# Five token-wise stages between two attentions as one program over four chunks of tokens

### What is the reference?

```python
x = x + attn_a0(norm(x))      # 16 heads of 8, rotary, softmax over the tokens
x = x + moe(norm(x))          # below
x = x + attn_b0(norm(x))      # below
x = x + moe(norm(x))          # the same weights
x = x + recurrence(norm(x))   # below
x = x + lora_ffn(norm(x))     # below
x = x + attn_b1(norm(x))      # 16 heads of 8, linear bias, softmax over the tokens
x = x + lora_ffn(norm(x))     # the same weights

def moe(x):           # 8 experts, 4 of width 128 and 4 of 256; all are computed for all tokens
    probs = sigmoid(x @ router.T)              # the two largest of each token, divided by their sum
    return sum(share[:, e] * (relu(x @ w1[e]) ** 2 @ w2[e]) for e in range(8))

def attn_b0(x):       # a second norm with eps 1e-6, scale and bias; 16 heads of 64
    # attends, causally, over the batch axis of length 2: token s of sequence 1 sees token s of
    # sequences 0 and 1, token s of sequence 0 sees itself
    ...

def recurrence(x):    # V, Q gelu'd, F through a sigmoid; lam = lb + (1 - lb) * F; scanned over the batch axis
    # S_0 = k_0 v_0;  S_1 = lam_1 S_0 + k_1 v_1 with k = 1 - lam, heads of 2;  out = (q . S) @ W_out
    ...

def lora_ffn(x):      # top 2 of 8 by a softmax gate; one shared FFN of width 512 with a rank 16 addend per expert
    return sum(gate * (relu(x @ wi.T + bi + (x @ A[e].T) @ B[e].T) @ wo.T + bo) for e in top_two)
```

### Which lines change?

The five stages after the first long attention (experts, pair, experts, recurrence, lora) become one block, written out without loops. Each stage is a class with one method per engine and chunk, and takes `insert` calls at which the norm of the next stage, and half of its routing, are put into the engine's order. A chunk is now two tiles of each sequence, at the same positions. The norm works on one chunk; its root is made by GpSimd with `pow` and a Newton step (two roots and a product, 14 steps, for the pair stage's two norms), no longer by ScalarE's Sqrt. One PSUM bank, `turn_ps`, serves transposes, logits, low-rank products and choices one after the other, in an order fixed by `turn_order`. All weights of the five stages are loaded at the block's start. The norm of the second long attention is made in the lora stage, its fixed rows are loaded in its operand stage, and the last lora stage is such a block by itself. The arithmetic of the stages is otherwise that of before.

```diff
+PAIRED = CHUNK // BATCH
+TILE_OF = [[b * SEQ_TILES + PAIRED * c + r for b in range(BATCH) for r in range(PAIRED)] for c in range(CHUNKS)]
...
+class Shared:
+        self.banks = core.psum(ctx, "banks", [P, 6, CW])
+        self.turn_ps = core.psum(ctx, "turn_ps", [P, CW])
+        self.small_ps = core.psum(ctx, "small_ps", [P, CW])
+        self.order = turn_order(kinds)
...
+class Norm:
+    def stats(self, dve, c):
+        for j, t in enumerate(TILE_OF[c]):
+            last = dve.bn_stats(self.own[:, c * CHUNK + j, :], self.core.x[:, t, :])
...
+        for j in range(CHUNK):
+            last = dve.bn_aggr(self.moments[:, c, j, :], self.own[:, c * CHUNK + j, :])
+        last.then_inc(self.moments_ready.sem, 1)
+    def root(self, pool, c):
...
+        def inverse_root_of(var, eps, out):
+            then(pool.tensor_scalar(shifted, var, 1.0, eps, ALU.mult, ALU.add))
+            then(pool.tensor_tensor(out, shifted, self.core.minus_half[:, 0:CHUNK], ALU.pow))
+            then(pool.tensor_tensor(spare, out, out, ALU.mult))
+            then(pool.tensor_tensor(spare, spare, shifted, ALU.mult))
+            then(pool.tensor_scalar(spare, spare, -0.5, 1.5, ALU.mult, ALU.add))
+            return pool.tensor_tensor(out, out, spare, ALU.mult)
...
+    def scale(self, dve, c):
+        dve.wait_ge(self.rooted.sem, self.rooted.at(c + 1))
...
+        for j, t in enumerate(TILE_OF[c]):
+            last = dve.tensor_scalar(self.shared.normed[:, c % 2, j, :], self.core.x[:, t, :],
+                                     self.moments[:, c, j, 0:1], self.rstd[:, c, j:j + 1], ALU.subtract, ALU.mult)
+    def turn(self, pe, c):
+        pe.wait_ge(self.normed_ready.sem, self.normed_ready.at(c + 1))
+        self.shared.wait_empty(pe, ("norm", self.k, c))
...
+class Experts:
+    def step_pe(self, pe, c, before, insert):
+        for m in range(HIDDEN_BLOCKS):
+            n = c * HIDDEN_BLOCKS + m
+            if n + self.UP_AHEAD < CHUNKS * HIDDEN_BLOCKS:
+                self.up(pe, n + self.UP_AHEAD, before)
+            self.down(pe, n, before)
+            if m == 4:
+                insert("turn")
+            if m == 7:
+                insert("route")
+            if m == HIDDEN_BLOCKS - 2:
+                insert("ahead")
+    def step_dve(self, dve, c, insert):
+        insert("stats")
+        for e in range(EXPERTS):
+            self.add(dve, c, e)
+            if e == 1:
+                insert("scale")
+            if e == 5:
+                insert("route")
+    def step_pool(self, pool, c, insert):
+        insert("root")
...
+class PairAttention:
+    def step_dve(self, dve, c, insert):
+        for r in range(PAIRED):
...
+            if r == PAIRED - 1:
+                insert("scale")
+            dve.wait_ge(self.exp_ready.sem, self.exp_ready.at(t + 1))
...
+            if t:
+                self.add(dve, t - 1)
+            if r == 0:
+                insert("stats")
+        insert("route")
...
+class Recurrence:
+    FEATURES = (("f", 0), ("f", 1), ("q", 0), ("v", 0), ("q", 1), ("v", 1),
+                ("f", 2), ("f", 3), ("q", 2), ("v", 2), ("q", 3), ("v", 3))
+    def step_pe(self, pe, c, before, insert):
+        if c == 1:
+            self.feature(pe, "f", 2, before)
+            self.feature(pe, "f", 3, before)
+        if c % 2 == 0:
+            self.feature(pe, "q", c, before)
+            self.feature(pe, "v", c, before)
+        if c:
+            self.out(pe, c - 1)
+        if c % 2 == 0:
+            self.feature(pe, "q", c + 1, before)
+            self.feature(pe, "v", c + 1, before)
+        self.sums(pe, c, before)
+        insert("turn")
+        insert("route")
+        insert("ahead")
...
+class Lora:
+    def step_dve(self, dve, c, insert):
+        for m in range(self.F):
+            self.sum_of(dve, c * self.F + m)
+            if m == 0 and c:
+                self.add(dve, c - 1)
+                insert("stats")
...
+            if m in (0, 2) and c + 1 < CHUNKS:
+                self.multiply(dve, c + 1, m // 2)
+            if m == 1 and c:
+                insert("scale")
+        insert("route")
...
+def run_flow(core, stages, norms, loads=(), spread=None, arrived=None):
+    def due_turns(k, c):
+        if k == 0 and c == 0:
+            return [(norms[0], 2, None), (norms[0], 3, None)]
+        if c == 0:
+            return [(norms[k], CHUNKS - 1, stages[k - 1])]
+        return [(norms[k + 1], c - 1, stages[k])] if k + 1 < len(norms) else []
+    def due_route(k, c):
+        if c == 0 and isinstance(stages[k], (Experts, Lora)):
+            return stages[k], 1
+        if c == 2 and k + 1 < len(stages) and isinstance(stages[k + 1], (Experts, Lora)):
+            return stages[k + 1], 0
...
 def program(...):
-        experts()
-        pair()
-        experts()
-        recurrence()
-        lora()
...
+            middle(xT_ali, ali)
+            long_attention(ali, W_ALI, False, DH ** -0.5, rows_ali, None, 0, xT=xT_ali)
+        ending()
```

More of the change, by code:

```diff
@@ L119, in semaphore, with counted @@
         return self.counts[name]
+    def counted(self, name, total):
+        count = self.semaphore(name)
+        now = Count(count.sem, count.before)
+        count.passed(total)
+        return now
 def field(tile, places, name):
@@ new lines, in down @@
+    def down(self, pe, n, before):
+        c, m = divmod(n, HIDDEN_BLOCKS)
+        e = self.EXPERT_OF[m]
+        pe.wait_ge(self.square_ready.sem, self.square_ready.at(n + 1))
+        if m == self.FIRSTS[e]:
+            if c == 0 and e < 2:
+                if before:
+                    before.wait_bank(pe, 4 + e)
+            else:
+                pe.wait_ge(self.added.sem, self.added.at(c * EXPERTS + e - 1))
+        for j in range(CHUNK):
+            last = pe.matmul(self.shared.banks[:, 4 + e % 2, j * P:(j + 1) * P],
+                             self.square[:, n % self.BUF, j * P:(j + 1) * P],
+                             field(self.weights, W_MOE, "w2")[:, m * P:(m + 1) * P],
+                             start=m == self.FIRSTS[e] and j == 0,
+                             stop=m == self.FIRSTS[e] + EXPERT_BLOCKS[e] - 1, skip_group_check=True)
+        last.then_inc(self.out_ready.sem, 1)
@@ new lines, in head_pe @@
+    def head_pe(self, pe, before):
+        pe.wait_ge(*self.loaded)
+        for n in range(self.UP_AHEAD):
+            self.up(pe, n, before)
+    def step_pe(self, pe, c, before, insert):
[10 more added lines that the diff above has]
+                insert("ahead")
@@ new lines, in head_pe, with first_choice_pe, first_choice_dve, step_pe @@
+    def head_pe(self, pe, before):
+        pe.wait_ge(*self.loaded)
+        for n in range(self.F):
+            self.up_base(pe, n, before)
+    def first_choice_pe(self, pe):
+        for i in range(2):
+            self.choose(pe, 0, i)
+    def first_choice_dve(self, dve):
+        for i in range(2):
+            self.multiply(dve, 0, i)
+    def step_pe(self, pe, c, before, insert):
+        if c == 0:
+            self.up_first(pe, 0, before)
+            self.up_first(pe, 1, before)
+            self.up_second(pe, 0)
+        if c == 1:
+            self.turn_picks(pe, 1)
+        for m in range(self.F):
+            n = c * self.F + m
+            if m in (0, 2) and c + 1 < CHUNKS:
+                self.choose(pe, c + 1, m // 2)
+            if n + 2 < self.ALL:
+                self.up_first(pe, n + 2, before)
+            if n + 1 < self.ALL:
+                self.up_second(pe, n + 1)
+            self.down(pe, n, before)
+            if m == 1:
+                insert("turn")
+        insert("route")
@@ new lines, in step_act @@
+    def step_act(self, act, c, insert):
+        if c == 0:
+            act.wait_ge(*self.loaded)
+            self.relu_first(act, 0)
+            self.relu_first(act, 1)
+            self.relu_second(act, 0)
+        if c == 1:
+            self.copy_picks(act, 1)
+        for m in range(self.F):
+            n = c * self.F + m
+            if n + 2 < self.ALL:
+                self.relu_first(act, n + 2)
+            if n + 1 < self.ALL:
+                self.relu_second(act, n + 1)
+            if m == 1:
+                insert("turn")
+        insert("route")
@@ new lines, in step_dve @@
+    def step_dve(self, dve, c, insert):
+        for m in range(self.F):
+            self.sum_of(dve, c * self.F + m)
+            if m == 0 and c:
+                self.add(dve, c - 1)
+                insert("stats")
+            if m == 0 and not c:
+                insert("stats")
+                insert("scale")
+            if m in (0, 2) and c + 1 < CHUNKS:
+                self.multiply(dve, c + 1, m // 2)
+            if m == 1 and c:
+                insert("scale")
+        insert("route")
@@ new lines, in tail_dve, with ahead_pool, step_pool, store_chunks @@
+    def tail_dve(self, dve):
+        self.add(dve, CHUNKS - 1)
+    def ahead_pool(self, pool):
+        pass
+    def step_pool(self, pool, c, insert):
```

(129 more changed lines are left out.)

1552 lines of the change are left out of this document (839 added, 713 removed).

### What does the profiler show before the change?

The page is one execution under the profiler, slowest core; times in us unless marked ns, Lnnn a source line. Parts: engine busy times, 40 slices in busy tenths (PEclk is TensorE's granted clock), DMA queues, the critical chain, the costliest instruction groups (busy, mean ns, idle before and its releaser), DMA issues. The chain is left out here.

```text
span 1147.6 us, 18882 instructions
## 1 busy us (share of the span) xinstructions
PE 954.1 (83%) x6684; PEld 489.2 (43%) x6684; DVE 703.4 (61%) x1538; ACT 601.8 (52%) x1143; POOL 130.9 (11%) x244
## 2 busy tenths in 40 slices
PE   4326999999969993898899778985699999996898
PEld 2212333332237772465677534543233333323554
DVE  4968999995053446475544574334889999503432
ACT  1222488778825762322477543335167877883333
POOL 0130122212100000000000010002022222211000
PEclk9655799999988996898799897998579999988899
DMA  3031111100010002000100000004411110000000
GB/s 96 28 115 52 30 57 30 30 3 2 1 56 1 0 1 92 1 0 3 53 0 0 10 19 15 0 0 115 116 30 48 40 29 3 3 1 33 1 9 27
DMA packets 22563, 33.03 MB, mean 29 GB/s; under 512 B 5824, under 2 KB 14400, under 8 KB 22080
## 3 DMA queue, kind: packets, MB, share of 16 engines
q1 hardware_dynamic: 22488, 32.04, 9.7%
HBM read 24.29 MB, written 7.34 MB: 28 GB/s over the span
## 5 line engine op out<-in xcount | busy, mean ns | idle before, releaser
L1162 ACT ACTIVATE probs<-score_ps 128x512 f32<-128x512 f32 (+2 forms) x640 | 310.4, 571 | 75.2 <-PE score_ps L1050 73.0
L1113 DVE TENSOR_REDUCE negmax<-side_ps 128x2 f32<-128x1024 f32 (+3 forms) x256 | 285.5, 1169 | 24.5 <-PE side_ps L1015 23.4
L1050 PE MATMUL score_ps<-q_stack,k_stack 54*128 54x512 bf16 (+3 forms) x768 | 168.6, 347 | 7.2 <-ACT probs L1162 3.4
L1073 PE MATMUL sums_ps<-probs,v_tok 128*9 128x512 f32 (+3 forms) x1536 | 163.7, 506 | 2.3 <-ACT sums L1152 2.2
L1015 PE MATMUL side_ps<-k_stack,q_stack 54*128 54x512 bf16 (+3 forms) x768 | 142.0, 370 | 9.8 <-DVE negmax L1113 8.7
L1527 DVE SCALAR_TENSOR_TENSOR x<-out_ps,share,x 128x128 f32 x256 | 72.1, 344 | 85.9 <-PE out_ps L1452 83.3
L1452 PEld LDWEIGHTS out_ps<-moe,square 128*128 128x128 f32 x768 | 100.2, 191 | 44.0 <-issue 42.5
L1200 POOL TENSOR_SCALAR_AFFINE_SELECT probs<-probs 128x512 f32<-128x512 f32 (+1 forms) x120 | 78.8, 672 | 287.1 <-ACT probs L1162 280.5
L1441 PE MATMUL hidden_ps<-xT,moe 128*128 (+1 forms) x192 | 101.4, 615 | 0.2
L1452 PE MATMUL out_ps<-moe,square 128*128 128x128 f32 x768 | 100.6, 275 | 0.0
L1050 PEld LDWEIGHTS score_ps<-q_stack,k_stack 54*128 54x128 bf16 x768 | 55.1, 96 | 97.2 <-ACT probs L1162 76.4
(11 more groups left out here) (202 smaller groups left out, 1230.7 us busy)
## 6 DMA issues: line engine op xcount, KB each, us to landing
moe<-w_moe SPq DMA_DIRECT2D x2, 1540.0 KB, 6.9
parts_rot<-parts SPq DMA_DIRECT2D x4, 768.0 KB, 3.7
parts_ali<-parts SPq DMA_DIRECT2D x4, 768.0 KB, 5.9
w_pair<-w_pair SPq DMA_DIRECT2D x1, 2561.0 KB, 9.4
w_lora<-w_lora SPq DMA_DIRECT2D x2, 906.0 KB, 4.7
q_stack<-parts_rot SPq DMA_DIRECT2D x16, 96.0 KB
k_stack<-parts_rot SPq DMA_DIRECT2D x16, 96.0 KB
q_stack<-parts_ali SPq DMA_DIRECT2D x16, 96.0 KB
```

What stands on the lines that cost most here:

```text
L1050: last = pe.matmul(score_slot(m)[:, at:at + b - a], k_stack[own(s), first + kt * P:first + (kt + 1) * P], q_stack[own(s), first + a:first ...
L1073: last = pe.matmul(sums_ps[j * SLOT:j * SLOT + DH + 1, a - half * CW:b - half * CW], v_tok[:, g * GROUP + j, kt, :], probs[:, (g * N + i) ...
L1113: last = dve.tensor_reduce(negmax[:, :, pair, first:first + step * (len(segments) - 1) + 1:step], bank[:, :, 0:len(segments) * n_keys * P] ...
L1162: act.activation(probs[:, u % PROBS_RING, j, 0:w], score_slot(m)[:, 0:w], ACT.Exp).then_inc(exp_done.sem, 1)
```

### How long did it take before?

| | us |
|---|---|
| time before, median of 3 runs (1146.07 to 1147.5) | 1146.89 |
| profiled execution, own time | 1149.3 |
| profiled execution, span | 1147.6 |
| TensorE busy (share of the span) | 954.1 (83%) |
| VectorE busy | 703.4 (61%) |
| ScalarE busy | 601.8 (52%) |
| GpSimd busy | 130.9 (11%) |

### What did the forecast say?

TensorE paces the stages and one chain their edges, 120 us, of which at most some 71 can go; less 10, 9, 8 and 6 leaves 38, plus 5 and 5, minus 2 gives 46: 1,101 us, range 1,080 to 1,122.

### Did it help?

The kernel now needs 3.5% more time.

The kernel after takes 1186.53 us, median of its runs (1186.01 to 1187.66); before took 1146.48 beside it (1145.44 to 1147.5). The ratio is 1.0351, with a 95% interval of 1.0333 to 1.0369: the change makes the kernel 40 us slower. The profiled execution took 1186.34 us, with a span of 1184.6 against 1147.6 before.

What follows compares the result with a forecast made beforehand.

Steps and rivals of the forecast that it cites:

- edges of pair and second experts, less their TensorE work: Edges around the pair attention: their idle time goes under the matmuls of the stage before, gaining 34.6 us.
- the three other edges, net: Remaining stage edges: 18.4 us gained, after giving back 10 us for the first stage and 8 us in the recurrence.
- first four loops, beyond that TensorE work: Loops holding inserted pieces: 15 us lost, 9 us in the two-token attention and 6 us for in-order waits.
- norm before the second attention: Norm ahead of the second attention: about 5 us gained, since three of its four chunks are made early.
- loops written out, block changes: Loops written out and shorter block changes: perhaps 5 us more gained.
- last lora block: Last lora stage: roughly breaks even.
- fixed rows: Fixed rows loaded later: may cost 2 us.
- 6 us for all waits in the in-order queues: Engine queues: 6 us lost, mostly VectorE awaiting GpSimd's double root, 14 steps at some 0.25 us, between two additions.
- 9 us for the pair's loop: Two-token attention: 9 us lost, four scalings and half a routing in a VectorE-to-TensorE loop with 1.51 us slack a tile.
- The path named to the other side: Some 20 inserts each halt VectorE and TensorE if roots are slow: 3 us each, about 1,160 us; chance of slower 0.05.

### Why was the prediction wrong?

The forecast was 1,101 us, 46 faster; measured were 1186.5, 40 slower. The main cause: norms and routing of the next stage (in the last block, the stage's own), put into the in-order queues of the loops, lengthened five loops by 83.3 us, while the edges and heads that they came from gave only 54.7. What a piece waits for, the whole loop then waits for. By TensorE's busy time times the granted clock, an estimate from the windows of the two traces, some 32 of the 83.3 us are its own work that moved in (the five loops held 80.1, 63.4, 80.1, 57.2 and 57.2 us of it before, and 88.1, 70.5, 87.0, 62.3 and 62.5 after). The other 51 are waits and lower clock, for which the forecast had given back 15.

Term by term, in us gained, by the stretches of the two profiled executions, whose spans differ by 37.0 us. TensorE's own work in the two edges that vanish is taken at full clock, 16.4 us (9.41 × 0.65 + 16.88 × 0.61), the way the forecast did:

| term | foreseen | measured |
| --- | --- | --- |
| edges of pair and second experts, less their TensorE work | +34.6 | +34.5 |
| the three other edges, net | +18.4 | +1.9 |
| first four loops, beyond that TensorE work | −15 | −44.5 |
| norm before the second attention | +5 | +3.5 |
| loops written out, block changes | +5 | −0.7 |
| last lora block | 0 | −24.0 |
| fixed rows | −2 | −7.8 |
| sum | +46 | −37.1 |

The four loops also took in TensorE's work from the other edges, by the estimate above 27 us in all and not 16.4. That leaves 34 us beyond it: 14 in the first experts, 8 in the pair, −1 in the second experts, 14 in the first lora.

- **The edges that can vanish: right.** The two edges around the pair attention went from 29.9 and 23.0 us to 0.7 and 1.3. In the second experts, whose inserted norms have a single root, TensorE is busy for all of the loop's 86.99 us at full clock: there the pieces cost no more than its own part, as forecast.
- **The other edges: wrong.** The recurrence with the edge behind it took 66.1 us and takes 66.0. Lora's head shrank from 29.4 to 4.9 us, but the recurrence grew from 36.7 to 61.0, since the routing is a chain over three engines (VectorE spends 14 us in it) and the recurrence's own short round trips can't cover it. With the pieces in another order the recurrence fell to 43.9 us and the head grew back to 21.8: moved, not hidden. In front of the first experts, half of the work left in the head still took 20.5 of 22.2 us, since the chain stays and only its columns are halved, and 2.4 us of the other chunks' statistics stand there too.
- **The step that failed most: 6 us for all waits in the in-order queues.** Beyond TensorE's moved work the loop of the first experts lost 14 us, that of the first lora 14 and that of the last one 17. The forecast counted mostly GpSimd's double root (one after the other, for the pair stage's two norms), as 14 steps of 0.25 us; there are 15. The small steps do take 0.21, but the two powers take 1.01 each; the root took 5.7 us, and VectorE stood 3.63 of them between two additions. TensorE, with both output banks full, then stood 2.79 us. In two of the three chunks with such a root it ran on at its lower clock: two matmuls of 512 columns took 1.91 us instead of 1.02. The loop of the first experts grew by 21.9 us, of which 8 are TensorE's moved work. With the scaling placed two experts later, and transposes and routing behind it, the wait was 0.64 us, the loop 13.0 shorter with TensorE busy 87.55 of 90.37 us at full clock, and the kernel 16 us faster, at 1170.6; no work was taken away. A single root costs little: three chunks of the second experts that hold a norm with it took 21.46 us each instead of 21.0.
- **9 us for the pair's loop: about the right size, by another wait.** The loop grew by 14.9 us, of which 7 are TensorE's moved work. The slack of 1.51 us a tile that the forecast went by was VectorE's, while TensorE stands 2.75 us for the inserted scalings, with the next tile's products behind them in its queue.
- **"The last lora block breaks even": wrong by 24.** That block put back alone gave 24.7 us (1161.8). Its norms and routing can only hide under its own loop, and that loop is one of round trips. Left without inserts it takes 58.95 us as before; with them 81.4. The forecast priced the lora loops at nothing beyond the 6 us for waits; the first one grew by 18.6. With the second half of the routing left out in both lora blocks, their loops fell by 9.3 and 9.0 us. What is left over 59.0 is 9.3 and 13.3 us. I put it down to the inserted norms, since two sums around one stayed 8.5 us apart (3.1 before); the norms were not taken out by themselves, and low-rank products stayed too.
- **Halving: not seen.** From scores to gates, half the tokens take 7.15 us, where all took 6.3. The steps themselves take 4.7 against 5.9; the rest is a wait for the exponential, 2.42 us against 0.38, because ScalarE now copies a low-rank product ahead of it.
- **Fixed rows: 2 foreseen, 7.8 measured.** The loads sit ahead of the stores that ScalarE waits for before it fills a buffer again (10.46 us). With the rows issued after two of the stores that wait was 1.41 us, but the loads of the attention's stacks then stood behind the rows, its first maximum came 17.6 us later behind the stage's last copy, and the kernel took 10 us more.
- **The path named to the other side was the right one.** It said 3 us for each of some 20 inserts, 60 us and 1,160, under a condition of a slow root. It happened with 83.3 us in the loops, and only in part from the root: the double one did it in the first experts, waits for logits and exponentials did it in lora. Its condition was too narrow, and 0.05 for slower was far too little.

How the growth of the pair's loop divides between scalings, transposes and routing was not tried, nor the later scaling together with the last block put back.

### What carries over to other kernels?

Before work is moved from an idle edge into a loop, list for each engine's queue what the moved piece will wait for at that point, and compare each wait with how long the loop's buffers last meanwhile; a chain across several engines is a row of such waits. Insert a piece only once its input has been ready for a while (here: scale four additions after the moments, not two), and don't cut in two a chain whose steps cost three quarters as much for half of the data. A stage without a neighbour to hide under, here the last block, gained nothing from being cut into pieces.

### What did the runs show of the hardware?

- A power on GpSimd for 128 × 4 numbers took 1.01 us, a product 0.21: the two powers are 2 of the 5.7 us of the double root.
- VectorE's steps of the routing took 0.22 us on 64 columns and 0.29 on 128. The Trainium skill's "VectorE: DVE Perf Modes", section "The TRN2 errata — SBUF-src ops pay a fixed extra latency per instruction", says that each instruction pays a fixed latency once, so that many small ones pay it many times; the traces agree, with these two numbers.
- Behind waits of TensorE of 2.79 and 2.97 us inside busy loops, two matmuls of 512 columns took 1.91 and 2.07 us, against 1.02. Behind 2.77 us in the next chunk they took 1.02, and behind 2.75 us in the pair attention four took 1.88, which is full speed. The granted clock was 0.93 from 383 to 409 us, around the 2.79 us, and 1.00 from 409 to 434, around the 2.77. The runs do not show what decides it. The chunk with the slower matmuls took 26.15 us, the one without 24.47.
- Loads of the fixed rows issued ahead of stores on the same queue held these up: the wait for one store was 10.46 us, and 1.41 with the rows behind it. Then the loads of the stacks behind the rows came late, and TensorE's first product of the attention waited 25.69 us.
